# Attention sums in W1, residual products ahead of the dense ones, and no slots for empty experts, in a graph layer with routed experts

### What does the change do?

- W1 is kept with 1032 columns for each of its six row blocks. VectorE writes the eight sums into columns 1024 to 1031 (`wa1_sums`, all 48 in one run after window pair 1), and `dense(t, c)` has three parts: columns 0 to 511, 512 to 767 and 768 to 1031, in banks 0, 1 and 4. `small` goes; `dense_keep` copies the eight columns to `as_ad`.
- Wr1 is loaded first and W1 last, both in halves. `res1` 0 to 5 (tiles 0 to 2) stand ahead of all dense products, with histograms 0 and 1 between them; the transposes run up to four tiles ahead. The other 14 residual products keep the places of stage two from its start, so that one stands after the last mask (two before) and two after `rrow_turn` (seven before).
- The copies of the first six residual products go to two buffers `rst_e`, and SP stores them before the zero-filling, which now waits for each tile's dense products.
- `norm_stats` of tiles 2, 3, 4, 5, 6, 7, 8, 9 follow window pairs 0, 1, 2, 4, 6, 8, 10, 12. The first window no longer waits for the tiles 2 to 9 of x.
- ScalarE makes one exponential row ahead of the copy of the last residual product.
- The least number of slots is 1 for expert 0 only.

```diff
-WIN = (0, 2, 3, 3, 3, 3, 3, 3, 3, 2)
+R0 = 6
+WIN = (2, 2, 2, 2, 2, 2, 3, 3, 3, 2)
+W1C = C1 + 8
...
             for j in range(2):
-                sp.dma_start(w1s[:, :, j * 512:(j + 1) * 512], W1[...]).then_inc(ld_w1[j], 16)
+                sp.dma_start(wr1s[:, :, j * 512:(j + 1) * 512], Wr1[...]).then_inc(ld_wr1[j], 16)
...
-            sp.dma_start(wr1s, Wr1.rearrange("(k p) c -> p k c", p=128)).then_inc(ld_wr1, 16)
+            for j in range(2):
+                sp.dma_start(w1s[:, :, j * 512:(j + 1) * 512], W1[...]).then_inc(ld_w1[j], 16)
...
+            for t in range(R0 // 2):
+                sp.wait_ge(res1_kept, 2 * t + 2)
+                if t:
+                    sp.wait_ge(res1_stored, 32 * t)
+                rows(sp, res1_d[t], rst_e[t % 2], res1_stored)
             for t in range(NT):
-                sp.wait_ge(dense_act, min(2 * t + 4, 2 * NT))
+                sp.wait_ge(dense_act, 3 * t + 3)
                 zero_rows(xs_d, t)
...
+            for p in range(NP):
+                if p == 1:
+                    dve.wait_ge(ld_x, 32)
+                t = {0: 2, 1: 3, 2: 4, 4: 5, 6: 6, 8: 7, 10: 8, 12: 9}.get(p)
+                window(2 * p)
+                window(2 * p + 1)
+                if p == 1:
+                    wa1_sums()
+                if t is not None:
+                    if t == 2:
+                        dve.wait_ge(ld_x, 32)
+                    norm_stats(t)
...
-            own.link(v.tensor_scalar(n_f, n_f, 1.0, None, ALU.max))
+            own.link(v.tensor_scalar(n_f[:, 0:1], n_f[:, 0:1], 1.0, None, ALU.max))
...
             for i in range(EBUF):
                 exps(0, i)
-                res_keep(NT + 4 + i)
-            for i in range(NT + 4 + EBUF, 2 * NT):
-                res_keep(i)
+                if i == 0:
+                    res_keep(2 * NT - 1)
...
+            def dense(t, c):
+                bank, c0, c1 = ((0, 0, 2 * HC), (1, 2 * HC, 3 * HC), (4, 3 * HC, W1C))[c]
+                if t:
+                    pe.wait_ge(dense_act, 3 * t - 2 + c)
+                elif c == 0:
+                    pe.wait_ge(ld_w1[0], 16)
+                    pe.wait_ge(res1_kept, R0 - 1)
+                elif c == 1:
+                    pe.wait_ge(ld_w1[1], 16)
+                    pe.wait_ge(res1_kept, R0)
+                else:
+                    pe.wait_ge(wa1_ready, 1)
+                for kk in range(KD):
+                    last = mm(ps[bank][0:TP, 0:c1 - c0], xTt[t][:, kk, :], w1s[:, kk, c0:c1], start=(kk == 0),
+                              stop=(kk == KD - 1))
...
-            dense(0, 0)
+            res1(0)
...
+            res1(1)
+            pe.wait_ge(consts, 1)
+            pe.wait_ge(table_ready, 1)
+            turn_x(1)
+            for t in range(1, R0 // 2):
+                pe.wait_ge(xt_ready, 2 * t + 2)
+                res1(2 * t)
+                hist(t - 1)
+                res1(2 * t + 1)
+                turn_x(t + 1)
+            w = 2
             for t in range(NT):
+                pe.wait_ge(xt_ready, 2 * t + 2)
+                dense(t, 0)
+                hist(w)
+                dense(t, 1)
+                dense(t, 2)
+                if t + 4 < NT:
+                    turn_x(t + 4)
                 for i in range(1, WIN[t]):
                     hist(w + i)
```

More of the change, by code:

```diff
@@ L191, in gnn_ffn @@
         lhc = a(4, NW)
-        gi = r3(a(2 * NCH, NW), 2)
-        win_in = r3(a(2 * NCH, NW), 2)
+        rst_e = [a(C1, TP) for _ in range(2)]
+        gi = r3(rst_e[0][0:NW, 0:2 * NCH], 2)
+        win_in = r3(rst_e[1][0:NW, 0:2 * NCH], 2)
         iscr = jmax1[:, 0:2 * NCH].bitcast(I32)
@@ L289, in gnn_ffn @@
         ld_w1 = [sem(f"ld_w1_{j}") for j in range(2)]
-        ld_wr1 = sem("ld_wr1")
+        ld_wr1 = [sem(f"ld_wr1_{j}") for j in range(2)]
         ld_br1 = sem("ld_br1")
@@ L769, in window, with wa1_sums @@
                                     ALU.is_equal).then_inc(onehot_ready[b], 1)
-            def wa1_part(i0, i1):
-                for i in range(i0, i1):
+            def wa1_sums():
+                dve.wait_ge(ld_a, 32)
+                for i in range(2 * H * KD):
                     kk, m, h = i // (2 * H), i // H % 2, i % H
+                    if kk == 0 and m == 0 and h % 2 == 0:
+                        dve.wait_ge(ld_w1[h // 2], 16)
                     if i >= 3:
@@ L778, in wa1_part @@
                         scale=1.0, scalar=0.0, op0=ALU.mult, op1=ALU.add,
[L779 to L802, removed]
+                        accum_out=w1s[:, kk, C1 + m * H + h:C1 + m * H + h + 1]).then_inc(wa1_step, 1)
+                dve.wait_ge(wa1_step, 2 * H * KD)
+                dve.sem_inc(wa1_ready, 1)
+            for p in range(NP):
[10 more added lines that the diff above has]
+                    norm_stats(t)
+            dve.wait_ge(dense_act, 3 * NT)
             own.link(v.tensor_scalar(as_sl, as_ad[:, :, 0:H], SLOPE, None, ALU.mult))
@@ L1111, in xt_keep, with dense_keep @@
                 s.copy(xTt[t][:, 4:6, :].rearrange("p a b -> p (a b)"), ps[7][:, 0:2 * TP]).then_inc(xt_ready, 1)
-            def dense_keep(t, j):
-                act.wait_ge(dense_done, 2 * t + j + 1)
-                s.copy(xl[:, t, 2 * j:2 * j + 2, 0:HC], r3(ps[j][0:TP, :], 2)).then_inc(dense_act, 1)
+            def dense_keep(t, c):
+                act.wait_ge(dense_done, 3 * t + c + 1)
+                if c == 0:
+                    last = s.copy(xl[:, t, 0:2, 0:HC], r3(ps[0][0:TP, :], 2))
+                elif c == 1:
+                    last = s.copy(xl[:, t, 2, 0:HC], ps[1][0:TP, 0:HC])
+                else:
+                    s.copy(xl[:, t, 3, 0:HC], ps[4][0:TP, 0:HC])
+                    last = s.copy(as_ad[:, t, :], ps[4][0:TP, HC:HC + 8])
+                last.then_inc(dense_act, 1)
             def hist_keep(w):
@@ L1131, in norm, with res_keep @@
                              scale=rs2[:, b:b + 1]).then_inc(xn_ready, 1)
-            xt_keep(0)
-            w = 0
-            a = 0
+            def res_keep(n):
+                t, j = divmod(n, 2)
+                act.wait_ge(res1_done, n + 1)
+                if n == 0:
+                    act.wait_ge(range_cols, 1)
+                if n == 4:
+                    act.wait_ge(res1_stored, 32)
+                if j == 0 and t > R0 // 2:
+                    act.wait_ge(res1_stored, 32 * t)
+                to = rst_e[t % 2] if n < R0 else rst
+                s.copy(to[:, j * 512:(j + 1) * 512], ps[j][0:TP, :]).then_inc(res1_kept, 1)
+            xt_keep(0)
+            for t in range(R0 // 2):
+                res_keep(2 * t)
+                norm(t + 1)
+                if t:
+                    hist_keep(t - 1)
+                res_keep(2 * t + 1)
+                xt_keep(t + 1)
+            w = 2
             for t in range(NT):
                 dense_keep(t, 0)
[L1138 to L1144, removed]
+                if t + 4 < NT:
+                    norm(t + 4)
+                hist_keep(w)
                 dense_keep(t, 1)
-                if t + 1 < NT:
-                    xt_keep(t + 1)
+                dense_keep(t, 2)
+                if t + 4 < NT:
+                    xt_keep(t + 4)
                 for i in range(1, WIN[t]):
                     hist_keep(w + i)
-                    if t >= SM0 and a < NT:
-                        small_keep(a)
-                        a += 1
                 w += WIN[t]
@@ L1161, in mask @@
                              scale=-1.0).then_inc(lmt_ready, 1)
[L1163 to L1170, removed]
+            act.wait_ge(dense_act, 3 * NT)
             mask(0)
-            res_keep(0)
-            res_keep(1)
+            res_keep(R0)
+            res_keep(R0 + 1)
             for h in range(H):
@@ L1453, in mask_turn @@
                 return last
[L1455 to L1469, removed]
+            res1(R0)
+            res1(R0 + 1)
             pe.wait_ge(xt_ready, 2 * NT)
@@ L1515, in _ @@
                 rrow_turn(0, c)
-            res1(NT + 3)
+            res1(2 * NT - 2)
             pe.wait_ge(rrow_kept, 3)
             tr(ps[7][0:2 * H * NT, 0:TP], adm.rearrange("p q h t -> p (q h t)"), idt).then_inc(adm_turned, 1)
-            for n in range(NT + 4, 2 * NT):
-                res1(n)
+            res1(2 * NT - 1)
             pe.wait_ge(res1_kept, 2 * NT)
```

79 lines of the change are left out of this document (28 added, 51 removed).

### What did one profiled run look like?

The page is one execution under the profiler, slowest core; times in us unless marked ns, Lnnn a source line. Parts: engine busy times, 40 slices in busy tenths (PEclk is TensorE's granted clock), DMA queues, the critical chain, the costliest instruction groups (busy, mean ns, idle before and its releaser), DMA issues.

```text
span 1210.5 us, 15458 instructions
## 1 busy us (share of the span) xinstructions
PE 1113.4 (92%) x4537; PEld 724.7 (60%) x4538; DVE 696.0 (57%) x1650; ACT 363.2 (30%) x632; POOL 143.0 (12%) x281
## 2 busy tenths in 40 slices
PE   6886899999999999999999999999996398989994
PEld 3454567665558888865656556656664265646662
DVE  5788899179227777779656416767765222222322
ACT  1121122143237777730101023810100132323331
POOL 3000000000000000001001000002322122323332
PEclk9899899999999999999999998999997699989998
DMA  9635334531113400144222000474444645364423
GB/s 246 231 115 191 126 107 161 198 98 51 34 63 121 163 1 1 34 116 133 60 66 62 26 26 26 116 259 116 117 117 135 231 132 200 134 212 141 133 77 103
DMA packets 52956, 141.63 MB, mean 117 GB/s; under 512 B 8633, under 2 KB 16985, under 8 KB 52641
## 3 DMA queue, kind: packets, MB, share of 16 engines
q1 hardware_dynamic: 40673, 107.39, 27.2%
q0 software_dynamic: 8480, 23.16, 6.1%
q10 hardware_dynamic: 3744, 10.35, 2.9%
HBM read 82.89 MB, written 62.27 MB: 120 GB/s over the span
## 4 chain that ended last, share of the span: by engine, by line
PE 43%; issue 34%; DVE 9%; DMA 8%; DVEq 3%; POOL 1%; ACT 1%; SPq 0%; ACTq 0%; POOLq 0%
PE PSA L1609 10%; PE PSA L1559 9%; PE PSA L1548 7%; PE PSA L1682 6%; PE PSA L1694 6%; DVE RW2X L765 3%; DMA RX<-in_x 2%; DVE RW2X L767 2%; DMA xs_d<-RB,RW2X 2%; DMA RW<-out,RW 2%; DMA out<-RW 1%; PE PSA L1671 1%; DVE RB L776 1%; DVEq L765 1%; DVEq L761 1%
## 5 line engine op out<-in xcount | busy, mean ns | idle before, releaser
L1532 PE MATMUL PSA<-RW2X 125*125 125x257 f32 x800 | 174.0, 380 | 0.7 <-ACT RB L1168 0.7
L1532 PEld LDWEIGHTS PSA<-RW2X 125*125 125x125 f32 x800 | 149.7, 188 | 25.4 <-ACT RB L1168 1.5
L1609 PE MATMUL PSA<-RW2X,RW 125*125 125x385 f32 (+1 forms) x360 | 122.4, 489 | 0.0
L827 DVE TENSOR_TENSOR RW2X<-RW2X 125x625 f32<-125x625 f32 x80 | 64.9, 811 | 87.7 <-ACT RW2X L1203 87.6
L1363 PE MATMUL PSA<-RW,RX 128*125 128x512 f32 x240 | 114.0, 626 | 0.9 <-ACT RX L1111 0.9
L1682 PE MATMUL PSA<-RW2X,RW 128*128 (+1 forms) x300 | 107.7, 512 | 7.1 <-ACT RW L1294 7.1
L1559 PE MATMUL PSA<-RW2X,RX 128*125 128x384 f32 x320 | 108.4, 494 | 1.0 <-DVE RW2X L911 1.0
L1548 PE MATMUL PSA<-RW2X,RX 128*125 128x384 f32 x320 | 105.1, 487 | 2.2 <-ACT RX L1214 1.4
L1463 PE MATMUL PSA<-RW,RX 128*125 128x512 f32 x240 | 105.6, 594 | 0.0
L1694 PE MATMUL PSA<-RW2X,RW 128*128 x300 | 101.2, 487 | 1.3 <-DVE RW L1088 1.3
L1203 ACT ACTIVATE RW2X<-RX,RK 125x625 f32<-125x625 f32 x120 | 91.5, 811 | 31.3 <-PE PSA L1532 31.3
(11 more groups left out here) (271 smaller groups left out, 1350.9 us busy)
## 6 DMA issues: line engine op xcount, KB each, us to landing
xs_d<-RB SPq DMA_DIRECT2D x10, 3108.0 KB, 12.0
RW2X<-in_L_ffn_W SPq DMA_DIRECT2D x16, 1152.0 KB, 8.8
RW<-xs_d ACTq DMA_DIRECT2D x26, 388.5 KB, 3.1
res_d<-RB SPq DMA_DIRECT2D x10, 448.0 KB
RX<-res_d SPq DMA_DIRECT2D x10, 448.0 KB
RX<-in_x SPq DMA_DIRECT2D x12, 336.0 KB
RX<-adm_d SPq DMA_DIRECT2D x6, 610.4 KB
xr_d<-RW2X SPq DMA_DIRECT2D x10, 336.0 KB
```

What stands on the lines that cost most here:

```text
L827: v.tensor_tensor(e[:, 0], e[:, 0], e[:, 1], ALU.max).then_inc(exp_joined, 1)
L1532: last = mm(ps[n % 7][0:TP, 0:XW], ering[:, (p * NT + m) % EBUF, 0, i * TP:(i + 1) * TP], xl[:, m, p // 2, :], start=(m == 0), stop=(m == ...
L1609: last = mm(ps[PAIR[t % 3][c]][0:TP, 0:DW - c], p2[m][:, t * TP:(t + 1) * TP], xl2[:, m, c, 0:DW - c], start=(m == 0), stop=(m == NT - 1))
```

### What were the times without the change?

| | us |
|---|---|
| median of 3 runs | 1211.76 (1211.03 to 1214.81) |
| the profiled execution | 1212.22 |
| its span, first to last instruction | 1210.5 |
| TensorE busy | 1113.4 (92%) |
| VectorE busy | 696.0 (57%) |
| ScalarE busy | 363.2 (30%) |
| mean granted clock of TensorE | 0.964 |

### What did the forecast say?

Stage one was taken as TensorE with holes waiting for VectorE's one-hots, the second half as a plain TensorE queue. Terms -6.0, -24.8 and -16.5 sum to -47.3 from 1212.22, so 1165 us; range 1161 to 1170, 1157 to 1174 with rivals.

### Did it help?

Faster: a run takes 3.9% less time than it did.

The changed kernel takes 1166.09 us (median of 4, 1162.72 to 1167.09) against 1212.97 of the kernel before in the same comparison; the ratio is 0.9609 [0.9583, 0.9635], so 46.9 us or 3.9% less. A second measurement of the same two gave 1164.32 and 0.9593 [0.9568, 0.9619]. The profiled execution took 1167.09 us with a span of 1165.4, against 1212.22 and 1210.5.

What follows compares the result with a forecast made beforehand.

Steps and rivals of the forecast that it cites:

- Stage one: From the start to 223.7 us instead of 229.66, a gain of 6.0; tile 3's transpose at 64.4.
- the hole: TensorE before the transpose of tile 3: waits from 58.3 to 64.4 for its statistics behind the 48 sums, 6.1 us.
- the slow product: Stage one, behind the hole: a slow clock adds 1.6 us, bounds 0 and 2.5.
- the tile: Stage one, a tile's product with W1: wide records 5.2 plus 24 narrow ones at 0.22 each, 10.5 us.
- rival A: Stage one: VectorE stays the bound, about +6 us, 1171; chance 0.12.
- W1: Load of W1 before the sums: lands at 44, bounds 41 and 46.7, no delay; the late end adds 2.7 us.
- Half two: Stage two before the attention: six products less, -30.9; waits of +1.6 before the row turns and +3.0 before the attention.
- The slow clock behind it: Start of the attention, after its wait: a slow clock costs 0 to 2.5 us, 1.5 taken.
- Slots: Expert loop: two empty slots at 8.73 us go, -17.5, plus 1.0 at a change of expert, -16.5.
- rival B: Stall at expert 2 to 4 goes with the empty slot and the clock holds: -5.6 us, 1159; chance 0.08.
- the 1.0 that the sum adds: Change from expert 2 to 4: the gather now moves 128 real rows, +1.0 us, bounds -4.6 and +3.
- the sum: Whole kernel: -6.0 - 24.8 - 16.5 = -47.3 us, giving 1164.5.

Runs made afterwards that it cites:

- x3: The changed kernel without residual products ahead (R0 = 0), all 20 in stage two at their old places: 1193.01 us, ratio 0.9828 to the kernel before.
- x4: The changed kernel with ScalarE's copy of the last residual product behind the third exponential row instead of the first: 1161.39 us, ratio 0.9571 to the kernel before.
- x1: The changed kernel with one slot again for each empty expert: 1180.81 us, ratio 0.9759 to the kernel before.
- x5: The changed kernel with the statistics of tile 3 ahead of the 48 sums: 1159.64 us, ratio 0.9562 to the kernel before.
- x9: The kernel before with only the slots of the empty experts removed: 1195.53 us, ratio 0.9859 to the kernel before.
- x2: The changed kernel with W1's product cut at 512, 512 and 8 columns, the sums a product of their own: 1181.33 us, ratio 0.9751 to the kernel before.
- x8: The changed kernel with the edits of x4 and x5 and one more residual product moved ahead of the row turns: 1155.63 us, ratio 0.9517 to the kernel before.

### Why the prediction held, point by point

*Stage one.* Foretold 64.4 for the transpose of tile 3 and 223.7 for the end; 63.98 and 223.62 were measured. Its parts: the hole 5.39 us (6.1 foretold), the slow product 1.1 (1.6), the tile 10.5 with narrow records at 5.34/24 = 0.22 us; the rest of the stage took 0.8 more than foretold. The Trainium skill, page "TensorE: Matmul & The Clock Gate", Why this matters for your kernels, advises to keep all dimensions at 512 or more for high efficiency. Read as a rule for the columns of one record it does not hold here: two narrow parts cost 5.34 us where one wide one costs 5.23, and the measurement decides. The early windows have no waits and no histogram after 64 us has one: rival A did not come. That the end agrees to 0.1 us is partly luck: the parts miss both ways, and the second trace of the same kernel has 227.65 where x lands late.

*W1.* Taken as 44, a value in the middle between 41 and 46.7 that no row gave; the third sum had it at 44.18. From 34 to 42 us the traffic, by the order of the loads most of it W1 in half rows, ran at 392 to 396 GB/s, so the 235 GB/s of the earlier trace rows was not the price of half rows. Busy time by stretch, kernel after:

```profile
40.00:42.00 2.00, 2.00 (x7) 0.79 (x6) 2.00 (x10) 0.00 (x0) 0.00 (x0) 1.00 1.06 396
```

*Half two.* Foretold -30.9 + 1.6 + 3.0 = -26.3 to the start of the attention, measured -26.19, with waits of 1.37 and 3.75 - 0.68 = 3.07. At the start the six products cost 1 us in the traces, within their scatter (x3), and the wait is the order on ScalarE (x4). The slow clock behind it: 1.5 taken, +1.65 in the attention. That term is less firm than it looks: with the same wait of 3.75 us x1 lost nothing (174.05), the second trace 2.6 and x5 2.7. Busy time of the first 13 us of the attention, kernel after, then x1:

```profile
322.33:335.00 12.67, 12.67 (x51) 10.70 (x52) 7.81 (x11) 7.21 (x10) 0.00 (x0) 0.87 0.27 93
```

```profile
322.26:335.00 12.74, 12.74 (x59) 11.06 (x60) 8.93 (x13) 8.74 (x12) 0.00 (x0) 1.00 0.28 95
```

The granted clock is 0.87 in the one and 1.00 in the other, 51 records against 59 in the same time.

*Slots.* Foretold -16.5, measured -16.70 in the trace, 17.1 (13.9 to 20.2) by x9. The stall at the change from expert 2 to 4 stayed (2.06 us and 6.63 for a product), so rival B, which needed it gone, fell. But the 1.0 that the sum adds is not where it was put. At that stall the two slots from 1042.13 to 1067.19 take 25.06 us where they took 25.60 before (1068.87 to 1094.47), 0.5 less, so the gather of real rows shows no price there. The loss is at the stall before it: three slots take 33.31 us (973.83 to 1007.14) instead of 32.12 (1001.84 to 1033.96). Timeline of TensorE there, the kernel before, then after:

```profile
1023.66 5.61 PE L1682 MATMUL PSA<-RW2X,RW 128*128 x12 [2.05 <-ACT RW L1294]
```

```profile
986.59 7.13 PE L1687 MATMUL PSA<-RW2X,RW 128*128 x12 [2.06 <-ACT RW L1303]
```

The wait is the same and the product behind it slower. With traces of 23 slots that differ by up to 5.9 us in this stage, agreement to 0.2 is luck.

*What I had not foretold.* 2.54 us are lost in the middle, whose work the change does not touch. The ten traces have 427.83 to 432.46 us there, x2 and x4 as short as before. Two places show it. At the wait for VectorE's line 878, x4 is as fast as the kernel before and the kernel after is not; timeline of TensorE, x4, then the kernel after:

```profile
520.69 1.07 PE L1516 MATMUL PSA<-RK,RW 125*128 125x125 f32 x8 [1.59 <-DVE RW L878]
521.60 10.49 PE L1564 MATMUL PSA<-RW2X,RX 128*125 128x384 f32 x32
```

```profile
524.65 1.60 PE L1516 MATMUL PSA<-RK,RW 125*128 125x125 f32 x8 [2.04 <-DVE RW L878]
526.04 11.68 PE L1564 MATMUL PSA<-RW2X,RX 128*125 128x384 f32 x32
```

I did not try to settle what decides whether the records behind that wait run slower. The other place is the wait for the first expert's rows; timeline of TensorE, the kernel before, then after:

```profile
954.15 1.54 PE L1671 MATMUL PSA<-RK,RW 128*128 128x128 f32 x6 [13.75 <-DMA RW<-xs_d]
```

```profile
926.12 1.54 PE L1676 MATMUL PSA<-RK,RW 128*128 128x128 f32 x6 [14.78 <-DMA RW<-xs_d]
```

This wait is 13.75 and 13.80 us in the two traces with the old order (before, x9) and 14.12 to 14.86 in all eight with the new one, which speaks for a part of the loss that comes with the change; its cause stays open. Without the 2.54 the trace would stand at -47.6, beside the -47.3 of the sum.

The total is met for the reasons foretold, but that 1166.09 stands within 1.6 us of the 1164.5 of the sum is luck as well: six more runs of the same kernel lie between 1160.99 and 1171.93.

### What carries over to other kernels?

A stretch in which the tensor engine waits for another engine is the place for work of the tensor engine that does not need what it waits for. Here the gain was nearly the whole length of that work where it stood before; but list what the moved work had covered there, since 1.4 and 3.1 us of waits appeared, and each went when one product or one copy was moved (x8, x4). Columns added to a product that is not yet full can be far cheaper than a product of their own: eight of them cost 0.11 us here with the split, and 1.23 alone. Look for loop trips that a safe minimum makes on empty data.

### What did the runs show of the hardware?

An isolated wait of TensorE does not always lower its clock. Behind 3.75 us the attention lost 0 to 2.7 us in five traces of the same order (174.05 to 176.79); behind 1.56 us x5 kept 2.4 GHz (1.00) and x8 was at 1.2 (0.50) and lost about 1.5 us; the wait before that one was 0.92 us in x5 and 1.20 in x8, and no run here shows whether that decides it. At the wait for line 878 the kernel after took 11.68 us for 32 records behind 2.04 us, and x8 took 10.48 behind 3.44: the longer wait does not always cost more. An estimate for such a term needs both ends, and one trace does not fix it. The other surprise was the load: behind x, in the stretch that is mostly W1's half rows, the traffic ran at up to 396 GB/s.
